# Count groups of 32 destinations split into two halves of 16, in a graph and feed-forward kernel

### What does this kernel compute?

```python
# x [1250, 512]; src, dst [20000], edges sorted by dst
# dst = int(1250 * uniform ** 2), src uniform over the 1250 nodes
def gnn(x, src, dst, W_self, W_neigh, b):
    msg_sum = segment_sum(x[src], dst, 1250)
    deg = segment_sum(ones(20000), dst, 1250)
    neigh = msg_sum / maximum(deg, 1.0)[:, None]
    h = x @ W_self + neigh @ W_neigh + b
    h = where(h >= 0, h, 0.01 * h)
    return h / maximum(sqrt(sum(h * h, axis=1, keepdims=True)), 1e-12)

xn = layernorm(x)
x = x + gnn(xn, src, dst, W_self, W_neigh, b) + linear_attention(xn, w_qkv, w_proj, b_proj)
x = x + bitlinear_ffn(layernorm(x), w_gate, w_up, w_down)   # ternary weights, FFN 1408
```

### What does the change do?

Each group keeps its bank and its 32 destinations, but its columns are now two halves of 16 destinations (160 columns each). Each half has its own first chunk, its own first round of three chunks, and one chunk in each later round; the number of later rounds is the larger one of the two halves. One chunk of one half is one `lo_hot` row, now written by its own instruction, one `key_hot` row of 160 elements, and one matmul of 160 columns. The ranges are found for 80 halves instead of 40 groups, and the register words are packed anew: VectorE now holds one word a group, TensorE one word for two.

```diff
-PAIR = 2
-PAIRS = 2
-RCH = PAIR * PAIRS
+SUBS = 2
+NSUB = SUBS * NWIN
-KEYS = WD * NT
+KEYS = WD // SUBS * NT
+FIRST = 3
-TAIL = HEADS * RCH
+TAIL = HEADS * SUBS * FIRST
...
-LONG = (2 ** HIGH_BITS - 1) // (RCH * UK)
+LONG = (2 ** HIGH_BITS - 1) // UK - FIRST + 1
...
-        key_hot = at("key_hot", [P, TAIL + RCH, KEYS], F16, WB)
-        lo_hot = at("lo_hot", [P, TAIL + RCH, P], F16, WB + 10240)
+        key_hot = at("key_hot", [P, TAIL + SUBS, KEYS], F16, WB)
+        lo_hot = at("lo_hot", [P, TAIL + SUBS, P], F16, WB + 6400)
...
-            def pair_rows(w, m, c):
-                dve.tensor_tensor(lo_hot[0:UK, m:m + PAIR, :],
-                                  iota[0:UK, 0:P].unsqueeze(1).to_broadcast([UK, PAIR, P]),
-                                  edge[0:UK, 0, bass.ds(c, PAIR)].unsqueeze(2).to_broadcast([UK, PAIR, P]), ALU.is_equal)
-                for n in range(PAIR):
-                    last = dve.tensor_scalar(key_hot[0:UK, m + n, :], iota[0:UK, :], float(w * KEYS),
-                                             edge[0:UK, 1, bass.ds(c + n, 1)], ALU.add, ALU.is_equal)
-                return last
+            def chunk_rows(g, m, c):
+                dve.tensor_scalar(lo_hot[0:UK, m, :], iota[0:UK, 0:P], edge[0:UK, 0, bass.ds(c, 1)], None, ALU.is_equal)
+                return dve.tensor_scalar(key_hot[0:UK, m, :], iota[0:UK, :], float(g * KEYS),
+                                         edge[0:UK, 1, bass.ds(c, 1)], ALU.add, ALU.is_equal)
...
-                first = dve.snap(first_chunk(w))
-                for u in range(PAIRS):
-                    pair_rows(w, w % HEADS * RCH + PAIR * u, chunk_at(first, PAIR * u)).then_inc(head_ready, 1)
+                for h in range(SUBS):
+                    first = dve.snap(first_chunk(w, h))
+                    for u in range(FIRST):
+                        last = chunk_rows(SUBS * w + h, (w % HEADS * SUBS + h) * FIRST + u, chunk_at(first, u))
+                    last.then_inc(head_ready, 1)
...
-                    with dve.Fori(turn[0], last) as r:
-                        for u in range(PAIRS):
-                            dve.wait_ge(tail_free, r * PAIRS + (u + 1))
-                            pair_rows(w, TAIL + PAIR * u, chunk_at(r * RCH + first, PAIR * u)).then_inc(tail_ready, 1)
+                    with dve.Fori(turn[0], end) as r:
+                        for h in range(SUBS):
+                            dve.wait_ge(tail_free, r * SUBS + (h + 1))
+                            chunk_rows(SUBS * w + h, TAIL + h, chunk_at(r + first[h], 0)).then_inc(tail_ready, 1)
...
-                def pair_counts(m):
-                    for n in range(PAIR):
-                        last = pe.matmul(ps[:, bank, 0:KEYS], lo_hot[0:UK, m + n, :], key_hot[0:UK, m + n, :],
-                                         start=False, stop=False, skip_group_check=True)
-                    return last
+                def add_chunk(h, m):
+                    return pe.matmul(ps[:, bank, h * KEYS:(h + 1) * KEYS], lo_hot[0:UK, m, :], key_hot[0:UK, m, :],
+                                     start=False, stop=False, skip_group_check=True)
...
-                for u in range(PAIRS):
-                    pe.wait_ge(head_ready, PAIRS * w + u + 1)
-                    last = pair_counts(w % HEADS * RCH + PAIR * u)
+                for h in range(SUBS):
+                    pe.wait_ge(head_ready, SUBS * w + h + 1)
+                    for u in range(FIRST):
+                        last = add_chunk(h, (w % HEADS * SUBS + h) * FIRST + u)
                 last.then_inc(head_free, 1)
...
                     with pe.Fori(turn[0], end) as r:
-                        for u in range(PAIRS):
-                            pe.wait_ge(tail_ready, r * PAIRS + (u + 1))
-                            pair_counts(TAIL + PAIR * u).then_inc(tail_free, 1)
+                        for h in range(SUBS):
+                            pe.wait_ge(tail_ready, r * SUBS + (h + 1))
+                            add_chunk(h, TAIL + h).then_inc(tail_free, 1)
```

More of the change, by code:

```diff
@@ L53 @@
 NWIN = NT * WPT
-KEYS = WD * NT
+SUBS = 2
+NSUB = SUBS * NWIN
+KEYS = WD // SUBS * NT
+FIRST = 3
 HEADS = 3
-TAIL = HEADS * RCH
+TAIL = HEADS * SUBS * FIRST
 LOOP_W = 3
-FIELD = 14
+FIELD = 8
 FFN = 1408
@@ L65 @@
 HIGH_BITS = 12
-LONG = (2 ** HIGH_BITS - 1) // (RCH * UK)
-LONG_MASK = sum(((63 // LONG) * LONG) << (6 * n) for n in range(WPT))
-LONG_FIRST = sum(((63 // LONG) * LONG) << (FIELD * n + 8) for n in range(2))
+LONG = (2 ** HIGH_BITS - 1) // UK - FIRST + 1
 LN_EPS = 1e-5
@@ L160, in gnn_mix_ffn_kernel @@
         rng = at("rng", [UNITS, 2, COLS], F32, E0 + 8192)
[L161 to L168, removed]
+        win = at("win", [NSUB, 5, CHUNKS_E], F32, E0 + 8224)
+        wcol = at("wcol", [NSUB, 8], F32, E0 + 11424)
+        unit_m = at("unit_m", [NSUB, 2, CHUNKS_E], F32, E0 + 11456)
+        thr = at("thr", [NSUB, 1], F32, E0 + 12736)
+        wrow = at("wrow", [1, 2, NSUB], F32, E0 + 12768)
+        wmax = at("wmax", [1, 2, NWIN], F32, E0 + 13408)
+        wfirst = at("wfirst", [1, NWIN, SUBS], F32, E0 + 13728)
+        wlong = at("wlong", [1, NT], F32, E0 + 14048)
+        wword = at("wword", [1, 3, NWIN], I32, E0 + 14112)
+        wreg = at("wreg", [1, NWIN + NWIN // 2], I32, small + 2016)
         ps = ctx.enter_context(nc.psum_tensor("ps", [P, 8, 512], F32))
@@ L249, in window_ps @@
         def window_ps(w):
-            return ps[:, A_BANK + w % 2, 0:KEYS].rearrange("p (d s) -> p s d", s=NT)
+            return ps[:, A_BANK + w % 2, 0:SUBS * KEYS].rearrange("p (d s) -> p s d", s=NT)
         def window_counts(w, q):
@@ L360, in gnn_mix_ffn_kernel, with load_words, field, has_low @@
         MIX_LAG = CH * KC
[L362 to L376, removed]
+        def load_words(engine, n, bits):
+            _, values = nc.values_load_multi_w_load_instructions(wreg[0:1, n:n + 4], engines=[engine], min_val=0, max_val=2 ** bits - 1)
+            return values
+        def field(word, n):
+            return (word >> (FIELD * n)) & (2 ** FIELD - 1)
+        def has_low(word, flag):
+            return (word >> (FIELD * flag)) > 0
         def chunk_at(first, n):
-            return nc.s_assert_within(first + n, 0, CHUNKS_E - PAIR, skip_runtime_bounds_check_because=
-                                      "a window's first chunk is at least 0 and its last round ends at most at the last chunk")
+            return nc.s_assert_within(first + n, 0, CHUNKS_E - 1, skip_runtime_bounds_check_because=
+                                      "a group's first chunk is at least 0 and its last round ends at most at the last chunk")
         block = ctx.enter_context(nc.Block())
@@ L488, in _ @@
             pool.memset(vx[:, :, :, P:P + 2], 1.0).then_inc(consts, 1)
-            pool.iota(thr[:, :], pattern=[[0, 1]], base=0, channel_multiplier=WD,
+            pool.iota(thr[:, :], pattern=[[0, 1]], base=0, channel_multiplier=WD // SUBS,
                       allow_small_or_imprecise_dtypes=True).then_inc(consts, 1)
@@ L906, in window_units @@
                 dve.wait_ge(consts, 5)
-                lowest, highest = (ps[0:NWIN, RANGE_BANK, a * CHUNKS_E:(a + 1) * CHUNKS_E] for a in (0, 1))
-                step(dve.tensor_scalar(wcol[:, 0:1], thr[:, :], float(WD), None, ALU.add))
+                lowest, highest = (ps[0:NSUB, RANGE_BANK, a * CHUNKS_E:(a + 1) * CHUNKS_E] for a in (0, 1))
+                step(dve.tensor_scalar(wcol[:, 0:1], thr[:, :], float(WD // SUBS), None, ALU.add))
                 step(dve.tensor_scalar(win[:, 0, :], highest, thr[:, 0:1], None, ALU.is_ge))
@@ L920, in window_rounds @@
                 step(dve.tensor_tensor(wcol[:, 4:5], wcol[:, 2:3], wcol[:, 3:4], ALU.subtract))
[L921 to L924, removed]
@@ L925, in window_rounds @@
-                dve.tensor_tensor(wcol[:, 3:4], wcol[:, 3:4], wcol[:, 6:7], ALU.min).then_inc(e_win, 1)
+                dve.tensor_scalar(wcol[:, 5:6], wcol[:, 4:5], -float(FIRST), 0.0, ALU.add, ALU.max).then_inc(e_win, 1)
             def windows_out():
                 dve.wait_ge(e_row, 1)
[L929 to L944, removed]
+                step(dve.tensor_copy(wrow[0:1, :, :], ps[0:1, EDGE_BANK, 0:2 * NSUB].rearrange("p (a n) -> p a n", a=2)))
+                more = wrow[0:1, 0, :].rearrange("p (n h) -> p h n", h=SUBS)
+                step(dve.tensor_tensor(wmax[0:1, 0, :], more[:, 0, :], more[:, 1, :], ALU.max))
@@ new lines, in windows_out @@
+                step(dve.tensor_scalar(wmax[0:1, 1, :], wmax[0:1, 0, :], -1.0, float(CHUNKS_E - FIRST), ALU.mult, ALU.add))
+                step(dve.tensor_tensor(wfirst[0:1, :, :], wrow[0:1, 1, :].rearrange("p (n h) -> p n h", h=SUBS),
+                                       wmax[0:1, 1, :].unsqueeze(2).to_broadcast([1, NWIN, SUBS]), ALU.min))
+                dve.scalar_tensor_tensor(out=wword[0:1, 0, :], in0=wfirst[0:1, :, 1], scalar=2.0 ** FIELD, in1=wfirst[0:1, :, 0],
+                                         op0=ALU.mult, op1=ALU.add)
```

(81 more changed lines are left out.)

### What does the profiler show before the change?

How to read it: one execution, slowest core, us unless ns; L and a number is a source line. 1 busy time by engine, 2 the same in 40 slices (tenths; PEclk the granted TensorE clock), 3 DMA queues, 4 the chain that set the end, 5 groups by cost and what they waited for, 6 DMA issues and landing times.

```text
span 501.8 us, 9022 instructions
## 1 busy us (share of the span) xinstructions
PE 465.8 (93%) x2516; PEld 382.3 (76%) x2516; DVE 407.7 (81%) x951; ACT 308.8 (62%) x742; POOL 202.7 (40%) x176
## 2 busy tenths in 40 slices
PE   1998999699897999989999999999999999999993
PEld 1787888489773667757777777776999999999992
DVE  4849735766786599976888888869999999999993
ACT  5185665522343547876766667348787777788772
POOL 1009400700400000000233322313799999999996
PEclk9999999999997999999999999999999999999998
DMA  8954442200022313333232220301111111010005
GB/s 326 379 183 137 142 120 65 84 1 2 0 86 63 79 61 97 100 118 88 64 87 75 65 65 24 75 22 33 32 33 32 33 33 31 13 26 8 0 3 204
DMA packets 47047, 38.71 MB, mean 77 GB/s; under 512 B 19598, under 2 KB 36270, under 8 KB 46992
## 3 DMA queue, kind: packets, MB, share of 16 engines
q1 hardware_dynamic: 46992, 38.06, 25.1%
HBM read 26.84 MB, written 6.89 MB: 67 GB/s over the span
## 4 chain that ended last, share of the span: by engine, by line
PE 79%; DVE 8%; ACT 3%; issue 3%; POOL 3%; DVEq 2%; DMA 1%; POOLq 0%; SPq 0%; ACTq 0%
PE ps L1237 29%; PE ps L1497 18%; PE ps L1413 10%; PE ps L1513 8%; PE ps L1340 6%; PE ps L1417 2%; PE ps L1229 2%; DVE key_hot L1022 2%; DVE ex L984 2%; ACT w_h L570 1%; POOL accT L551 1%; PE ps L1252 1%; DMA raw_w<-in_L_mix_w_qkv 1%; PE ps L1328 1%; DVE ex L857 1%
## 5 line engine op out<-in xcount | busy, mean ns | idle before, releaser
L1497 PE MATMUL ps<-xnT_h,t_w 128*128 128x384 f32 (+2 forms) x264 | 94.1, 357 | 1.0 <-DVE gate_s L1174 0.9
L1497 PE MATMUL ps<-xnT_l,t_w 128*128 128x384 f32 (+2 forms) x264 | 92.7, 352 | 0.0
L551 POOL TENSOR_TENSOR accT<-down_s,accT 128x512 f32<-128x512 f32 (+2 forms) x66 | 71.5, 1087 | 10.1 <-ACT down_s L762 9.0
L527 POOL TENSOR_TENSOR kf<-kf,b_bc 128x512 f32<-128x512 f32 x8 | 10.6, 1320 | 152.5 <-ACT kf L703 152.5
L1237 PE MATMUL ps<-w_h,xnT_h 128*128 128x512 f32 (+1 forms) x160 | 66.9, 418 | 4.3 <-DVE w_l L877 4.1
L1022 DVE TENSOR_SCALAR key_hot<-iota,edge 125x320 f16<-125x320 f16 x244 | 69.7, 327 | 0.1
L1018 DVE TENSOR_TENSOR lo_hot<-iota,edge 125x256 f16<-125x256 f16 x122 | 53.5, 438 | 16.8 <-PE ps L1340 9.3
L1237 PE MATMUL ps<-w_l,xnT_h 128*128 128x512 f32 (+1 forms) x160 | 64.3, 402 | 0.0
L1174 DVE SCALAR_TENSOR_TENSOR gate_s<-ps,sc,gate_s 128x512 f32<-128x512 f32 (+2 forms) x99 | 63.7, 644 | 0.6
L1237 PE MATMUL ps<-w_h,xnT_l 128*128 128x512 f32 (+1 forms) x160 | 63.8, 399 | 0.0
L1174 DVE SCALAR_TENSOR_TENSOR up_s<-ps,sc,up_s 128x512 f32<-128x512 f32 (+2 forms) x99 | 63.6, 642 | 0.0
(11 more groups left out here) (163 smaller groups left out, 1021.9 us busy)
## 6 DMA issues: line engine op xcount, KB each, us to landing
raw_w<-in_L_mix_w_qkv SPq DMA_DIRECT2D x3, 1024.0 KB, 6.1
piece<-in_L_ffn_w_gate SPq DMA_DIRECT2D x11, 256.0 KB, 4.7
piece<-in_L_ffn_w_up SPq DMA_DIRECT2D x11, 256.0 KB, 4.3
piece<-in_L_ffn_w_down SPq DMA_DIRECT2D x11, 256.0 KB, 3.3
raw_f<-in_L_ffn_w_gate SPq DMA_DIRECT2D x11, 256.0 KB, 2.7
raw_f<-in_L_ffn_w_up SPq DMA_DIRECT2D x11, 256.0 KB, 2.9
ternary_gate_up<-t_out SPq DMA_DIRECT2D x22, 128.0 KB, 1.7
raw_f<-in_L_ffn_w_down SPq DMA_DIRECT2D x11, 256.0 KB, 2.9
```

Of the source, the lines that this page charges most:

```text
L551: pool.tensor_tensor(acc_rows(t, slot), down_s[:, (add_turn(t, slot) - 1) % 3, 0:c1 - c0], acc_rows(t, slot), ALU.add).then_inc(added, 1)
L1497: last = pe.matmul(group_rows(t, slot), t_w[:, j % 3, n, part, :], xnT[q][:, n, c0:c1], start=(q == 0), stop=(q == 1))
```

### How fast was the old version?

| | before |
|---|---|
| median of 3 runs | 503.92 us |
| the profiled execution: its time, its span | 503.6 us, 501.8 us |
| mean granted TensorE clock | 0.985 |
| PE busy | 465.8 us (93%) |
| DVE busy | 407.7 us (81%) |
| ACT busy | 308.8 us (62%) |
| POOL busy | 202.7 us (40%) |
| chain that ended last | PE 79%, DVE 8%, ACT 3%, issue 3%, POOL 3% |

### What happened to the run time?

Change in run time: +5.3%.

The kernel became slower: 530.21 us, the median of four runs (529.92 to 532.26), against 503.99 us for the kernel before beside it. The ratio is 1.0531, with a 95% interval of 1.0509 to 1.0553. The profiled execution has a span of 528.1 us where it was 501.8 us.

What follows compares the result with a forecast made beforehand. TensorE was taken to set the pace from 184 us; minus 5, minus 3 and minus 3 us against plus 2 and plus 0.5 gave minus 8.5, taken as minus 8: 496 us, range 490.5 to 503.

Steps and rivals of the forecast that it cites:

- The count of chunks: All count groups: 244 chunks become 240 in first rounds plus about 58 in some 29 later rounds.
- a longer preparation: Ahead of the count groups: longer preparation of the ranges adds 0.5 us.
- The price of a matmul: TensorE's count groups: a 160-column matmul is bound by its columns and costs 0.07 to 0.09 us, against 0.14 for 320.
- TensorE sets the pace from 184 us on: Count groups from 184 us: the chain runs through TensorE with hardly a gap, so TensorE sets the pace.
- The price of a chunk on VectorE: VectorE's rows: separate 128- and 160-element compares cost 0.25 us a chunk, 75 us in all where 94 were spent.
- The loop: minus 3 us forecast: Message loop: its 28 groups go from 0.56 to about 0.45 us each on TensorE, minus 3 us.
- Group 0: plus 2 us forecast: Group 0: six later rounds at about 1.6 us become sixteen at 0.75 us, 12 us for 9.6, plus 2 us.
- The way to slower that the prediction named: Group 0's short rounds exceed 1.3 us (registers, branches, semaphores), 160-column matmuls cost 0.12 us: about 506 us; slower 0.12.
- The neighbour stage: minus 8 us forecast: Neighbour stage: nine groups go from 1.11 to about 0.55 us each, minus 5 us; TensorE's shorter wait, minus 3 us.
- a wait near 223 us: Near 223 us: TensorE's wait of 1.99 us and the slow clock behind it should mostly go, minus 3 us.

### Why was the prediction wrong?

The prediction was 496 us, with a range of 490.5 to 503, and the kernel took 530.2 us. The main cause is that VectorE, not TensorE, sets the pace once the change is in: a chunk's rows cost it 0.335 us and not the forecast 0.25 us, it had no room for them, and a later round costs it 0.5 us besides. TensorE's own work came as forecast.

**The count of chunks was right.** Some 58 chunks in 29 later rounds were forecast beside 240 in first rounds; there are 294 matmuls, so 54 in 27. The half microsecond for a longer preparation came too: group 0 opens 0.5 us later.

**The price of a matmul was right.** 0.07 to 0.09 us was forecast for 160 columns; six take 0.44 us, so 0.073 us each. The Trainium skill, "VectorE: DVE Perf Modes", section "The TRN2 errata", states for TensorE a time of max(60, 6 + columns) cycles at 2.4 GHz, by which 160 columns take an estimated 0.069 us; the trace agrees. With the rows of each half's third chunk left out in the loop, and TensorE's work as it was, a tile takes 10.73 us against 11.13 before the change, a gain of 0.40 us a tile where the forecast of 0.11 us a group makes 0.33 us.

**"TensorE sets the pace from 184 us on" was only half of the truth, and this is the first step that failed.** It was read from a chain that runs through TensorE without gaps. But in the same tiles VectorE was busy for 9.67 of 11.13 us, and the rest was no room: its longest gap there, 1.08 us, is "issue" in the profile, with no other engine waited for. After the change VectorE is idle for 1.59 us of 13.14, as much as before, while TensorE waits, and the chain lies on VectorE. The proof is the kernel before with only its key rows split in two in the message loop, about 1.5 us more VectorE work a tile and nothing else: it takes 515.45 us, 11.4 us more, and its tiles go from 11.1 to 13.6 us. Both engines needed nearly the whole tile; the chain names only the one that ended last.

**The price of a chunk on VectorE was mis-sized, and this is the second step: 0.25 us forecast, 0.335 us measured.** The forecast had VectorE's rows fall from 94 to 75 us in all; 294 chunks at 0.335 us are 98 us. It took a shorter row to be cheaper almost in proportion. A key row of 320 elements starts its successor after 0.213 us, one of 160 after 0.171 us, one of 80 after 0.150 us, and a lo row of 128 after 0.163 us: on a straight line through these 0.13 us belong to the instruction, whatever its length. Twelve chunks a tile at 0.385 us were 4.6 us; eighteen at 0.25 us would have been 4.5 us, and at 0.335 us they are 6.0 us. The same section of the Trainium skill says that VectorE pays a fixed cost for each instruction that reads SBUF, which many small tiles pay many times; the trace agrees, with these 0.13 us. With one third of the rows left out in the loop (twelve chunks again) the kernel takes 519.38 us, 10.8 us less than the changed kernel's 530.2.

**The loop: minus 3 us forecast, plus 11.7 us measured.** The first tiles still ran on rows written ahead: the second and third took 10.3 and 10.8 us, where they took 10.7 and 11.1 before. From the fifth on each costs 1.9 to 2.6 us more than before. Longer rows are 1.4 us of that. Part of the rest is GpSimd: rows that fall beside its instructions are held up (last section), for 0.9 to 1.5 us in five tiles before the change and for 1.7 us in three tiles and 2.8 us in a fourth after it. What these hold-ups alone cost wasn't tried.

**Group 0: plus 2 us forecast, plus 8.3 us measured.** Sixteen later rounds were forecast at 0.75 us each. There are sixteen, and each takes 1.17 us, 0.67 us of rows and 0.5 us that the loop itself costs. The way to slower that the prediction named, rounds of over 1.3 us bound by register work, branches and semaphores, is the mechanism, at a somewhat smaller size. Halving the number of rounds by two chunks a half brings group 0 from 18.5 to 13.5 us and the kernel to 523.12 us. With TensorE giving each row back ahead of its matmul (the edges of later rounds are then left out) the round stays at 1.18 us, so the wait for TensorE isn't it.

**Groups 1 and 2: nothing forecast, plus 2.9 us measured.** Between them TensorE, which had waited for rows up to 1.13 us at a time in group 1, ran at 1.2 GHz from 180.7 to 187.5 us, and twelve matmuls of 512 columns took 5.4 us instead of 2.9.

**The neighbour stage: minus 8 us forecast (5 for cheaper groups, 3 for a wait near 223 us), plus 2.7 us measured** from the close of group 2 to the loop's first degree sum. Groups 8 to 11, without later rounds, do come 3.4 us apart instead of 4.05. Groups 3 to 7 have later rounds, and a half has a single buffer row for them, which VectorE can't write again before TensorE has used it. VectorE stands idle for 2.25 and 2.74 us before such rows, `pn_l` comes late, TensorE waits for it once for 3.19 us, and its clock is at 1.2 GHz from 204.6 to 211.4 us. With each row given back ahead of its matmul these two idle times are 0.42 and 0.54 us, and the loop's first degree sum closes 4.0 us earlier. TensorE's wait for rows near 223 us, worth 3 us by the forecast, did go, but another took its place: before group 14 TensorE waits 2.83 us until ScalarE has copied group 12's bank. Before the change that copy had ended 2.2 us ahead of group 14, so this wait was new, and the sum had no term for it. In the changed kernel the chain passes it by, through VectorE's rows.

With both edits, fewer rows in the loop and fewer later rounds, the kernel takes 509.58 us. So the two take back 20.6 of the 26.2 us, though the first leaves VectorE with less in a tile (4.0 us of rows) than it had before the change (4.6 us). What is left lies ahead of the loop, where later rounds are still dearer than before and the chain now runs through a wait of 3.4 us before group 14, for ScalarE's copy and the load of feed-forward weights ahead of it. The rest of it wasn't taken apart further.

### What carries over to other kernels?

When the chain runs through one engine without gaps, read the second-busiest engine over one period of the steady loop, and ask what its idle time is made of before counting on it; an engine at 87% whose idle time is register work and short waits is full. Cutting an operation into halves saves columns on TensorE but hardly anything on VectorE, where a key row of 160 elements costs 0.17 us and one of 320 costs 0.21 us: count instructions there, not elements. A loop with a register count and a body of four such short instructions cost 0.5 us again in every round, so make the rounds large.

### What did the runs show of the hardware?

- A later round's price beside its rows was 0.50 us for four row instructions and 0.39 us for eight (1.73 us for 1.34 us of rows), and it did not change when TensorE's clock fell from 2.4 to 1.2 GHz within group 0, nor when its semaphore came earlier. Before the change, three of group 0's rounds of four chunks ran in 1.6 to 1.7 us, 0.1 us over their rows. Why the longer instructions cover the price wasn't tried; that the sequencer runs ahead behind them is only argued.
- One-hot rows are held up beside GpSimd. In this stretch of the kernel after, first VectorE and then GpSimd, a lo row of 0.25 us lasts 1.27 us, until GpSimd's sum has ended:

```profile
277.64 0.26 DVE L1016 TENSOR_SCALAR key_hot<-iota,edge 125x160 f16<-125x160 f16 x1
277.81 1.27 DVE L1015 TENSOR_SCALAR lo_hot<-iota,edge 125x128 f16<-125x128 f16 x1
279.00 0.25 DVE L1016 TENSOR_SCALAR key_hot<-iota,edge 125x160 f16<-125x160 f16 x1
```

```profile
277.68 1.35 POOL L524 TENSOR_TENSOR kf<-kf,b_bc 128x512 f32<-128x512 f32 x1 [8.32 <-ACT kf L700]
```

  The Trainium skill, "SBUF — State Buffer", section "Who interferes with whom", says that VectorE in its two-port modes and GpSimd take a shared port pair in turns, the second one waiting for the whole of the other's instruction; the trace agrees, as GpSimd's instruction ends at 277.68 + 1.35 = 279.03 and the held row at 279.08, though it does not show in which mode the row runs. From the spacings of starts, such hold-ups cost VectorE 0.9 to 1.5 us in a tile before the change (the five tiles from 264 us on), 1.7 us in three tiles after it and 2.8 us in the fourth (from 290 us on), and 0.6 to 1.1 us where one third of the rows was left out. How much of the loop's loss that is wasn't tried alone.
